# Order of work in the attention loop and its lead-in: feed-forward products behind the scores, projections behind attention, rotary factors first

**Profiler page.** One profiled execution on the slowest core, in us unless ns is written; L12 is line 12 of the kernel. 1 busy time (PEld: TensorE's weight loads), 2 busy tenths in 40 slices (PEclk: granted clock), 3 DMA queues, 4 the chain that ended last, 5 costly groups with the idle time before them and its releaser, 6 DMA issues.

```text
span 469.5 us, 10964 instructions
## 1 busy us (share of the span) xinstructions
PE 337.7 (72%) x4598; PEld 290.4 (62%) x4598; DVE 301.6 (64%) x782; ACT 195.8 (42%) x462; POOL 143.7 (31%) x156
## 2 busy tenths in 40 slices
PE   0049989799999990003695796558899879989890
PEld 0049779799999980002584555446668657867670
DVE  6966993415223339999897866986836990872502
ACT  2033043744443335776945362153460672251410
POOL 6947252400000009998174193000000300110303
PEclk9999985579999996555967997877999999989996
DMA  4999910000006929911899301100000000000000
GB/s 111 225 377 223 229 29 1 3 1 3 3 3 147 212 50 244 211 40 29 226 350 376 122 2 51 43 1 1 1 1 2 25 1 4 6 19 3 27 0 24
DMA packets 28111, 40.25 MB, mean 86 GB/s; under 512 B 2748, under 2 KB 24478, under 8 KB 25630
## 3 DMA queue, kind: packets, MB, share of 16 engines
q1 hardware_dynamic: 26526, 36.33, 29.0%
q0 software_dynamic: 1536, 3.22, 1.9%
HBM read 19.55 MB, written 20.97 MB: 86 GB/s over the span
## 4 chain that ended last, share of the span: by engine, by line
PE 51%; DVE 26%; POOL 8%; issue 7%; ACT 5%; DMA 2%; SPq 0%; DVEq 0%; POOLq 0%; ACTq 0%
PE psum L448 14%; PE psum L423 9%; PE psum L627 7%; PE psum L616 5%; DVE st L1020 5%; PE psum L398 3%; PE psum L597 3%; POOL work L1396 2%; DMA work<-h_rows,small 2%; PE psum L582 2%; DVE work L1186 2%; PE psum L569 1%; ACT h L781 1%; DVE work L1184 1%; DVE work L1188 1%
## 5 line engine op out<-in xcount | busy, mean ns | idle before, releaser
L448 PE MATMUL psum<-work 64*64 64x72 f32 x1024 | 69.7, 302 | 3.4 <-ACT work L688 3.4
L448 PEld LDWEIGHTS psum<-work 64*64 64x64 f32 x1024 | 65.7, 187 | 3.6 <-issue 3.6
L1418 POOL DMA_INDIRECT out_rows<-work,small x16 | 15.8, 985 | 163.8 <-DVE work L1284 161.1
L1374 POOL TENSOR_TENSOR work<-h,rwb 128x1024 f32<-128x1024 f32 x15 | 34.8, 2361 | 82.8 <-DVE h L1012 82.8
L1012 DVE TENSOR_TENSOR h<-h,work 128x576 f32<-128x576 f32 x32 | 24.3, 758 | 54.7 <-ACT work L697 54.6
L423 PE MATMUL psum<-s4in,shift 64*64 64x64 f32 x1024 | 48.9, 265 | 2.1 <-DVE h L975 2.1
L423 PEld LDWEIGHTS psum<-s4in,shift 64*64 64x64 f32 x1024 | 46.5, 177 | 2.5 <-issue 2.5
L697 ACT ACTIVATE work<-psum 128x576 f32<-128x576 f32 x32 | 20.8, 651 | 44.7 <-PE psum L448 44.7
L616 PE MATMUL psum<-h 128*128 128x272 f32 x128 | 33.1, 414 | 6.4 <-ACT h L744 6.4
L616 PEld LDWEIGHTS psum<-h 128*128 128x128 f32 x128 | 24.7, 197 | 13.9 <-ACT h L744 8.5
L744 ACT ACTIVATE work<-psum 128x256 f32<-128x256 f32 (+1 forms) x40 | 15.2, 384 | 42.5 <-PE psum L554 29.1
(11 more groups left out here) (249 smaller groups left out, 772.9 us busy)
## 6 DMA issues: line engine op xcount, KB each, us to landing
out_rows<-h SPq DMA_DIRECT2D x18, 512.0 KB, 6.6
h<-in_txt SPq DMA_DIRECT2D x16, 512.0 KB, 30.5
h_rows<-h SPq DMA_DIRECT2D x4, 2048.0 KB, 14.3
work<-in_img SPq DMA_DIRECT2D x1, 3072.0 KB, 22.1
work<-in_pos_emb SPq DMA_DIRECT2D x2, 512.0 KB, 24.7
h_rows<-h SPq DMA_DIRECT2D x4, 256.0 KB, 9.0
h<-in_w SPq DMA_DIRECT2D x1, 1024.0 KB, 4.9
work<-in_w SPq DMA_DIRECT2D x1, 1024.0 KB, 5.5
```

The source lines that it names most:

```text
L448: ins = mm(psum[h, GB * (n % CSLOT) + i // BCH, i % BCH:BCH * POS:BCH], toep[h, toep_of(ch), :, ch % TCH], xn[h, :, ch], start=True, stop= ...
L1374: pool.tensor_tensor(rw_products[:, p, :], h0[:, p, :], row1(rwb[:, :], RW_TILE), ALU.mult).then_inc(s["rwprod"], 1)
```

**Timings so far.**

| | before |
|---|---|
| Time, median of 3 runs (us) | 472.21 (471.39 to 472.57) |
| Profiled execution: its own time / its span (us) | 471.52 / 469.5 |
| Mean granted TensorE clock | 0.865 |
| TensorE busy (us) | 337.7 (72%) |
| VectorE busy (us) | 301.6 (64%) |
| ScalarE busy (us) | 195.8 (42%) |
| GpSimd busy (us) | 143.7 (31%) |
| Chain that ended last, by engine | TensorE 51%, VectorE 26%, GpSimd 8%, issue 7%, ScalarE 5%, DMA 2% |

**Computes.**

```python
def block(x):                      # x: (64, 144, 256), after a layer norm
    weights = x @ router_w + router_b
    sel_idx = sort(top_k(weights, 18).indices[:, :17])
    x_sel, w_sel = x[sel_idx], weights[sel_idx]
    hn = rmsnorm(x_sel, ln1)
    q, k, v = rope(heads(hn @ wq)), rope(heads(hn @ wk)), heads(hn @ wv)
    a = softmax(q @ k.T / sqrt(16) + attention_mask[sel_idx, sel_idx])   # 16 heads of 16
    x1 = x_sel + (a @ v) @ wo
    x2 = x1 + gelu(rmsnorm(x1, ln2) @ w1) @ w2                           # 1024 hidden
    out = zeros_like(x).at[sel_idx].set(x2 * w_sel)
    return out + x * (1 - sel_mask)
h = h + block(layernorm(h))
```

**Change tried.** The diff reorders the programs of TensorE, ScalarE and VectorE from the rotary factors to the end of the loop, and changes the plan of PSUM banks with them.

- Lead-in: ScalarE reads out all rotary factors before it normalises routed rows. VectorE projects group 0 after the statistics of that group alone; the output rows of the last two of nine chunks and the statistics of group 1 come behind it, those of groups 2 and 3 into iterations 0 and 1 of the loop. The mask rows are read out by ScalarE. Values of group 0 come behind the scores. Three clearings move from VectorE to GpSimd, ahead of the gathers, and a fourth (`yT`) behind them.
- Loop: the hidden layer of group g-1 comes directly behind the scores of group g, and the projections and values of group g+1 come behind attention, between the two halves of the feed-forward's outer product. The router weights of the tokens are computed between those and the merge.

Cut to its core:

```diff
 OUT_ACT = 5
+OUT_EARLY = 7
 RW_ACT = 15
...
-    plan += project(0) + [("u", s, i) for s in range(SG) for i in range(2)] + [("mask", 0, 0)]
+    first = project(0)
+    plan += first[:8] + [("u", s, i) for s in range(SG) for i in range(2)] + [("mask", 0, 0)] + first[8:]
     for s in range(SG):
+        if s >= 1:
+            plan += hidden(s - 1) + outer(s - 1)[:1]
         if s + 1 < SG:
...
         if s >= 1:
-            plan += hidden(s - 1) + outer(s - 1)
+            plan += outer(s - 1)[1:]
         plan += [("o", s, i) for i in range(4)]
...
-BY_ACT = ("cs", "xt", "v", "x2t", "h")
+BY_ACT = ("cs", "xt", "v", "x2t", "h", "u", "mask")
...
             rvar rstd g1 ssq rms1 rms1r gemm evv eva qk keys kx ownf own sc pin pexp pt pv ot ssq2 rms2 rms2r
-            hrow h2row fin va outca outcv outd outd01 mbank h1out poolw""".split()
+            hrow h2row zero yzero fin va outca outcv outd outd01 mbank h1out poolw""".split()
         s = {n: sem("s_" + n) for n in names}
...
                 pe.wait_ge(s["mbank"], 1)
-                pe.wait_ge(s["evv"], emptied[use_of[("u", SG - 1, 1)]][1])
+                pe.wait_ge(s["eva"], emptied[use_of[("u", SG - 1, 1)]][1])
                 for q in range(NQ):
...
             project(0)
-            values(0)
             masks()
...
                 scores(g)
-                if g + 1 < SG:
-                    project(g + 1)
-                    if g >= 1:
-                        values(g + 1)
-
-                if g >= 1:
+                if g == 0:
+                    values(0)
+                if g == 0:
+                    project(1)
+                else:
                     hidden(g - 1)
                 attend(g)
-                if g == 0:
+                if 1 <= g < SG - 1:
+                    project(g + 1)
+                if g + 1 < SG:
                     values(g + 1)
...
                     act.wait_ge(s["eva"], emptied[use_of[("cs", SG - 1, 1)]][1])
-                else:
+                elif g == 1:
                     first_diagonals(g)
...
-            rope_columns(0)
+            def mask_parts():
+
+                act.wait_ge(s["zero"], 1)
+                for g in range(SG):
+                    for i in range(2):
+                        rows = P if i == 0 else TOK - P
+                        empty(("u", g, i), su[0:rows, 2 + i, g * NC:(g + 1) * NC], bank(("u", g, i))[0:rows, 0:NC])
+
+            for g in range(SG):
+                rope_columns(g)
             routed_deviations(0)
             routed(0)
-            rope_columns(1)
             first_diagonals(0)
-            rope_columns(2)
-            rope_columns(3)
+            project(0)
+            mask_parts()
+            spread_keys(0)
+            empty(("mask", 0, 0), msk, bank(("mask", 0, 0))[:, 0:NC].rearrange("p (q k) -> p q k", q=NQ))
             routed_deviations(1)
-            project(0)
-            routed_deviations(2)
-            routed_deviations(3)
             routed(1)
             values(0)
-            spread_keys(0)
-            routed(2)
-            routed(3)
             for g in range(SG):
...
                     second_diagonals(g - 1)
+                    if g + 1 < SG:
+                        first_diagonals(g + 1)
+                    feed(g - 1)
+                exps(g)
+                if g >= 1:
+                    hidden(g - 1)
                 if g + 1 < SG:
                     project(g + 1)
-                    exps(g)
                     values(g + 1)
-                    if g >= 1:
-                        feed(g - 1)
-                else:
-                    feed(g - 1)
-                    exps(g)
-                if g + 1 < SG:
                     spread_keys(g + 1)
-                if g >= 1:
-                    hidden(g - 1)
+                if g <= 1:
+                    routed_deviations(g + 2)
                 second_rms(g)
+                if g <= 1:
+                    routed(g + 2)
             second_diagonals(SG - 1)
...
-            link(v.memset(su[:, 3, :], 0.0))
             for g in range(SG):
...
                 v.reciprocal(r1[:, q4], rms1[:, q4]).then_inc(s["rms1r"], 1)
+
+            def token_weights(g):
+
+                q4 = slice(4 * g, 4 * g + 4)
                 for q in range(4 * g, 4 * g + 4):
...
+            def out_rows(first, last):
+
+                for c in range(first, last):
+                    for j in range(CH):
+                        q = c * CH + j
+                        ins = v.tensor_scalar(h0[:, q, :], h0[:, q, :], vec[:, V_A, q:q + 1], vec[:, V_B, q:q + 1],
+                                              ALU.mult, ALU.add)
+                    ins.then_inc(s["outcv"], 1)
+
             v.wait_ge(s["va"], 1)
             v.wait_ge(s["h1out"], 128)
-            for c in range(OUT_ACT, NCH):
-                for j in range(CH):
-                    q = c * CH + j
-                    ins = v.tensor_scalar(h0[:, q, :], h0[:, q, :], vec[:, V_A, q:q + 1], vec[:, V_B, q:q + 1],
-                                          ALU.mult, ALU.add)
-                ins.then_inc(s["outcv"], 1)
+            out_rows(OUT_ACT, OUT_EARLY)
             routed_statistics(0)
...
             routed(0)
-
-            link(v.memset(qT.rearrange("p h t i -> p (h t i)"), 0.0))
-            routed_statistics(1)
-            routed_factors(1)
-            routed_statistics(2)
-            routed_statistics(3)
-
-            def mask_rows():
-                for g in range(SG):
-                    for i in range(2):
-                        o = begin(("u", g, i))
-                        rows = P if i == 0 else TOK - P
-                        v.tensor_copy(su[0:rows, 2 + i, g * NC:(g + 1) * NC], o[0:rows, 0:NC]).then_inc(s["evv"], 1)
-
-                v.wait_ge(s["evv"], emptied[use_of[("mask", 0, 0)] - 4][1])
-                v.memset(bank(("mask", 0, 0))[:, 0:NC], 0.0).then_inc(s["mbank"], 1)
-
-            def mask():
-                o = begin(("mask", 0, 0))
-                v.tensor_copy(msk, o[:, 0:NC].rearrange("p (q k) -> p q k", q=NQ)).then_inc(s["evv"], 1)
-                v.wait_ge(s["evv"], emptied[use_of[("mask", 0, 0)]][1])
...
                             v.wait_ge(s["eva"], emptied[use_of[("cs", SG - 1, 1)]][1])
+                            v.wait_ge(s["zero"], 1)
                         TT(tmp[:, 0], o[:, 0:NC], cs[:, 0, c0], ALU.mult)
...
                     v.wait_ge(s["pv"], g)
+                else:
+                    v.wait_ge(s["eva"], emptied[use_of[("mask", 0, 0)]][1])
                 p4 = pr.rearrange("p q c i -> p (q c) i")[:, :, 0:KSEL]
...
-            def outer(g):
-
-                if g == 0:
-
-                    rows_out(v)
-                    link(v.memset(yT.rearrange("p h t i -> p (h t i)"), 0.0))
-                for h in range(2):
-                    o = begin(("y", g, h))
-                    if g >= 1:
-                        v.wait_ge(s["gemm"], use_of[("yt", g - 1, 3)] + 1)
-                    v.tensor_copy(yT[:, h, :, 0:KSEL], o[:, 0:NC].rearrange("p (t i) -> p t i", t=SQ)).then_inc(s["evv"], 1)
+            def outer(g, h):
+
+                if g == 0 and h == 0:
+
+                    v.wait_ge(s["yzero"], 1)
+                o = begin(("y", g, h))
+                if g >= 1:
+                    v.wait_ge(s["gemm"], use_of[("yt", g - 1, 3)] + 1)
+                v.tensor_copy(yT[:, h, :, 0:KSEL], o[:, 0:NC].rearrange("p (t i) -> p t i", t=SQ)).then_inc(s["evv"], 1)
...
             project(0)
-            link(v.memset(oT.rearrange("p q h b i -> p (q h b i)"), 0.0))
-            routed_factors(2)
-            routed_factors(3)
-            mask_rows()
+            v.wait_ge(s["eva"], emptied[use_of[("mask", 0, 0)] - 4][1])
+            v.memset(bank(("mask", 0, 0))[:, 0:NC], 0.0).then_inc(s["mbank"], 1)
             spread_keys(0)
-            routed(1)
-            mask()
+            routed_statistics(1)
+            out_rows(OUT_EARLY, NCH)
+            routed_factors(1)
             for g in range(SG):
                 softmax(g)
+                if g <= 1:
+                    if g == 0:
+                        routed(1)
+                    routed_statistics(g + 2)
+                weights(g)
                 if g == 0:
-                    routed(2)
-                    weights(g)
-                if g + 1 < SG:
-                    project(g + 1)
-                if g >= 1:
-                    weights(g)
-                else:
-                    routed(3)
-                if g + 1 < SG:
-                    spread_keys(g + 1)
+                    project(1)
+                    spread_keys(1)
                 heads_out(g)
                 if g >= 1:
-                    outer(g - 1)
+                    outer(g - 1, 0)
+                if 1 <= g < SG - 1:
+                    project(g + 1)
+                    spread_keys(g + 1)
+                if g >= 1:
+                    outer(g - 1, 1)
+                token_weights(g)
```

(45 more changed lines are left out.)

**Outcome.** Run time went down by 0.71%.

| | before | after |
|---|---|---|
| Time, median of 20 runs each on one chip (us) | 471.44 (469.02 to 475.61) | 469.12 (464.78 to 473.89) |
| Ratio after/before, 95% interval | | 0.9929 (0.9901 to 0.9958) |
| Profiled execution: its own time / its span (us) | 471.52 / 469.5 | 472.03 / 470.0 |
| Mean granted TensorE clock | 0.865 | 0.857 |

The account below looks back on a forecast made before the run. VectorE was taken to set the pace in group 0, so the lead-in's gain is passed on: 472.2 us less 13 (lead-in) and 2 (group 0), nothing for the loop, gives 457 us, range 450 to 464.

Parts of the forecast that it names:

- 13 us from the lead-in: Before the first scores: rotary work ahead of output rows and later statistics, mask rows on ScalarE; scores near 275 instead of 290.
- 2 us from iteration 0: Attention loop, group 0: the last group's routed reductions leave VectorE's chain, which sets the pace there; about 2 us more.
- So I count nothing for the loop: Attention loop: hidden products fill softmax latency and remove a wait, against ScalarE's added work in groups 1 and 2; zero gain.
- a wait of 1.22 us: Attention loop: TensorE's wait for the first-norm diagonals, which hidden products right behind the scores were to take away.
- The rival that was named: Later output stores delay first-layer weights and ScalarE's order costs time in groups 1 and 2: 474 us; slower given 0.04.
- Its other half: Groups 1 and 2 of the loop: ScalarE's new order costs 6 us in each, helping use up the gain.

**Why the prediction was wrong.**

The forecast was 457 us: 13 us from the lead-in, 2 us from iteration 0, nothing from iterations 1 and 2. Measured were 469.12 us, 2.3 us below the 471.44 us before.

The main cause is iterations 1 and 2 of the attention loop. They give back most of what the lead-in gains: from scores to scores they take 47.5 and 45.6 us instead of 41.5 and 42.1, 9.4 us in all. With the loop alone put back as it was, and the new lead-in kept, the kernel took 461.7 us (ratio 0.9825), its iterations 42.0 and 42.1 us. The step of the prediction that failed is "So I count nothing for the loop". The rest of the miss is a smaller gain ahead of these iterations, 10.7 to 12.6 us for the 15 forecast.

- Lead-in, forecast 13 us, and 2 us of iteration 0. The mechanism was right, the size somewhat too large: in two traces the scores of group 0 ended at 279.4 and 281.2 (forecast near 275, before 290.0), the softmax began at 279.5 and 281.3 (forecast 277, before 290.2), and the scores of group 1 started 12.6 and 10.7 us earlier. The way there was another than forecast. The prediction had VectorE set the pace in group 0; in the changed kernel its attention weights were ready at 291.6, but attention started only at 295.85, 4.9 us earlier than before, since the projections of group 1 in front of it waited 3.3 us for diagonals that ScalarE makes behind the exponential, and ran at a lower clock (6.5 instead of 4.0 us). The gain came back at the merge, which before had waited 5.5 us for VectorE and then took 6.6 us instead of 3.6.
- Loop, forecast zero. The prediction named what ScalarE would do between the merge and the hidden layer, four routed rows (2.06 us) and both sets of diagonals (1.27 us each), and then set it off against a wait of 1.22 us without working it out. The traces have 3.1 us of waiting for second-norm diagonals in iteration 1 and 1.8 in iteration 2; the waits for first-norm diagonals that went away came to 1.5.
- Loop, what was not seen. In the new order of PSUM banks the fourth transpose of the next group takes the bank of the outer product's first half, and VectorE reads that out only behind the attention heads: 1.27 us in each iteration. The last transposes wait 0.37 us four times for the merge, which VectorE starts later, behind the router weights. Waits for the rotary work fell by 2.2 us. All waits of the two iterations came to 14.8 us instead of 9.4. In iteration 2, where the granted clock is 1.00 before and after, the iteration is 3.4 us longer, 2.8 of them in waits.
- That these two orders inside ScalarE's and VectorE's programs, and not the place of the hidden layer as such, cost the waits: with the second-norm diagonals ahead of the routed rows and VectorE's read-out ahead of the heads, the loop's new order kept, the waits fell to 9.6 us, iteration 1 to 42.0 us, and the kernel took 464.2 us (ratio 0.9862, interval 0.9793 to 0.9931). The changed kernel on the same chip took 468.7 us (0.9870 to 0.9959): the intervals overlap, but three of the four executions were faster than all ten of it. Iteration 2 stayed at 45.4 us, at a lower clock. Either order alone took 467.3 and 468.8 us, which is not told from the changed kernel.
- The clock, not in the forecast. In iteration 1 the second-norm transposes behind the long wait took 3.65 us instead of 2.0, the next query and key products 5.64 instead of 3.96: about 3.3 of the 9.4 us. The transposes of iteration 1 were slow (3.4 to 3.7 us) in all three traces that have the 3.1 us wait and fast (2.0) in the five other traces of the new loop, in which it was shortened, gone or filled; in iteration 2 they were slow twice (3.3 us) with no wait ahead of them. For the products it is less clear: behind the same bank wait of 1.27 us they took 5.64 us in three traces and 3.96 in three others. Filling the long wait with products brought the granted clock of that iteration to 1.00; but then, with a filling of the length of the wait, the same products of the next iteration took 5.64 us and the kernel still took 468.6 us. The Trainium skill, "TensorE: Matmul & The Clock Gate", section "What's actually happening", has it that the array is throttled by default and activity releases it; the filled iteration agrees (3.96 us). That the kernel as a whole gains from it, no run here shows.
- The clock does not explain the outcome as a whole. By the medians of the mean granted clock over all executions on one chip, the kernel before had 0.862, the changed kernel 0.873 and the one with the old loop 0.873; the last two differ by 7 us.
- What stays open: with the routed rows moved early and only the loop's order new, the kernel took 469.8 us, 8 us more than with the old loop. About 1.3 us in each of two iterations is the bank wait. Its mean granted clock was 0.861, in each of its ten executions below all four of the old loop. An estimate from the spread of the changed kernel's executions (3.3 to 4.1 us of time for 0.01 of mean clock) puts 4 to 5 of the 8 us down to that. Why the clock is lower in this version and not in the changed kernel, no run shows.
- The rival that was named, the weights of the hidden layer held back by later output stores, did not appear: the first wait for hidden products in iteration 1 was 0.56 us, for ScalarE's read-out. Its other half put 6 us of loss into each of iterations 1 and 2 by ScalarE's new order; measured were 6.0 and 3.4 us, from that order, the bank wait and the clock together. So that half was near in size, and right in naming ScalarE's order, though for only part of the loss.

**What to carry to other kernels.**

When products are reordered, walk every engine's program in the new order, in each iteration, up to the wait that ends last: work that is small (here 2 us of rows) can cost its full time once it stands between a merge and the product that waits for it. With banks used in turn, write down beside each product which read-out frees its bank and what stands ahead of that read-out; a new order of products changes all these pairs. Change the lead-in and the loop apart and time both, since here one part gained 10 us and the other lost 7.

**What the runs showed of the hardware.**

- The same program spreads by 2% on one core, and time goes with the granted clock: in the twenty runs after the change 464.78 us came with a mean clock of 0.877, 473.89 us with 0.854. Single traces are to be compared by stretches of equal clock.
- Stretches with time at the lower of the two levels (1.2 GHz) were not tied to one place: sixteen query and key instructions took 3.96 us at a granted clock of 1.00 or 5.64 us at 0.70, and the hidden products of the tail 7.66 us in one trace and 9.47 in another of the same kernel, with the same wait of 1.1 us ahead of the transposes before them. Nor does the wait just ahead decide it: behind a wait of 2.07 us for ScalarE's read-out (once 2.06), which every one of the ten traces has, the same sixteen hidden products took 5.64 us seven times and 3.97 us six times.
- The table load ahead of the square root, the exponential and the GELU took ScalarE 1.28 us each time; the copies and scalings between them needed none. The Trainium skill, "ScalarE: Activation LUTs", section "What ACT_TABLE_LOAD costs", gives about 1283 ns, which the trace bears out, and a drain that brings it to about 2.66 us, which it does not: the activation before ends at 309.77, the load starts at 309.79 and the square root at 311.08.
